# Scan states kept in PSUM in place of the decays, and read there by the product with C

### What is the reference?

```python
x = x + 0.5 * L0_ffn(layernorm(x))
x = x + L0_attn(layernorm(x))
x = x + 0.5 * L0_ffn(layernorm(x))
x = x + 0.5 * L1_ffn(layernorm(x))       # 8 experts
x = x + L1_attn(layernorm(x))
x = x + 0.5 * L1_ffn(layernorm(x))

# inside L1_attn: CHUNK = 32, d = 256 channels, n = 16 states
A = -jnp.exp(A_log)
dA = jnp.exp(jnp.einsum('bld,dn->bldn', delta, A))
dBu = jnp.einsum('bld,bln,bld->bldn', delta, Bm, u)
...
def step(carry, inp):                     # over the tokens of a chunk
    a, bu, c = inp
    carry = a * carry + bu
    y = jnp.einsum('bkdn,bkn->bkd', carry, c)
    return (carry, y)
init = jnp.zeros((Bsz, nc, d_inner, n_state), x.dtype)
_, ys = jax.lax.scan(step, init, (dA_c, dBu_c, C_c))
y = y * jax.nn.silu(res)
return y @ W_out.T + b_out
```

### Which lines change?

In the steps whose product DVE makes, the scan writes its states over the decays it reads, in dA (PSUM). The product with C reads them there and writes hs (SBUF). As the states have then taken the place of the zeros, DVE waits for its product and sets the first column of each of the 32 chunks (16 in each half) to zero again, and ScalarE's exponentials of the step after it wait for that (dA_zero) and not for the scan of their own half. The wait for TensorE's sum of two steps before moves from the scan to the product. In every fourth step, the one whose product GpSimd makes, all is as before. The letters of ORDER are new for every engine; the number of pieces of each thread is not.

```diff
...
@@ -356,6 +356,7 @@
         dbu_r = signal("dbu_r", STEPS)
         hs_r = signal("hs_r", 2 * STEPS)
         hc_pool, hc_dve = sem("hc_pool"), sem("hc_dve")
+        dA_zero = sem("dA_zero")
         sum_ps = signal("sum_ps", STEPS)
         yg_r = signal("yg_r", IC)
 
@@ -662,9 +663,11 @@
                 ch.add(ins)
                 ch.wait()
 
-            for r in range(2):
-                starts = dA[:, r * SEQ:(r + 1) * SEQ].rearrange("p (c t) -> p c t", t=CHUNK)[:, :, 0:1]
-                step(dve.memset(starts, 0.0))
+            def starts(a):
+
+                return a.rearrange("p (c t) -> p c t", t=CHUNK)[:, :, 0:1]
+
+            step(dve.memset(starts(dA[:, :]), 0.0))
             dve.wait_ge(pool_const, 2)
 
             def quantized(k, w, less):
@@ -930,23 +933,27 @@
                         for k in range(PAIRS):
                             s = c * PAIRS + k
                             j = i * STEPS + s
+                            by_gpsimd, _, by_dve = with_c(j)
                             for r in range(2):
                                 yield True
                                 dve.wait_ge(dA_r.sem, 2 * j + r + 1)
                                 if r == 0:
                                     dve.wait_ge(dbu_r.sem, j + 1)
-                                    if j >= 2:
+                                    if j >= 2 and by_gpsimd:
                                         dve.wait_ge(sum_ps.sem, j - 2 + 1)
                                 half = slice(r * SEQ, (r + 1) * SEQ)
-                                dve.tensor_tensor_scan(out=hs[:, j % 2, half], data0=dA[:, half],
-                                                       data1=dbu[:, j % 2, half], initial=0.0,
-                                                       op0=ALU.mult, op1=ALU.add).then_inc(hs_r.sem, 1)
-                            if not with_c(j)[0]:
+                                h = hs[:, j % 2, half] if by_gpsimd else dA[:, half]
+                                dve.tensor_tensor_scan(out=h, data0=dA[:, half], data1=dbu[:, j % 2, half],
+                                                       initial=0.0, op0=ALU.mult, op1=ALU.add).then_inc(hs_r.sem, 1)
+                            if not by_gpsimd:
                                 yield True
                                 dve.wait_ge(hs_r.sem, 2 * (j + 1))
-                                h = hs[:, j % 2, :]
-                                dve.tensor_tensor(out=h, in0=h, in1=bcast[:, j % SLOTS, 1, :],
+                                if j >= 2:
+                                    dve.wait_ge(sum_ps.sem, j - 2 + 1)
+                                dve.tensor_tensor(out=hs[:, j % 2, :], in0=dA[:, :], in1=bcast[:, j % SLOTS, 1, :],
                                                   op=ALU.mult).then_inc(hc_dve, 1)
+                                dve.wait_ge(hc_dve, by_dve)
+                                dve.memset(starts(dA[:, :]), 0.0).then_inc(dA_zero, 1)
                         yield True
                         dve.wait_ge(sum_ps.sem, j + 1)
                         dve.wait_ge(g4_r.sem, g4_r.at(i, 1))
@@ -1171,7 +1178,11 @@
                                 act.wait_ge(delta_r.sem, delta_r.at(i, 1))
                             table(ACT.Exp)
                             if j >= 2:
-                                act.wait_ge(hs_r.sem, j - 1)
+                                by_gpsimd, _, by_dve = with_c(j // 2 - 1)
+                                if by_gpsimd:
+                                    act.wait_ge(hs_r.sem, j - 1)
+                                else:
+                                    act.wait_ge(dA_zero, by_dve)
                             dst = dA[:, n % 2 * SEQ:(n % 2 + 1) * SEQ].rearrange("p (k t) -> p k t", t=CHUNK)[:, :, 1:]
                             src = delta[:, i % 2, c, :].rearrange("p (k t) -> p k t", t=CHUNK)[:, :, 1:]
                             act.activation(out=dst, in_=src, func=ACT.Exp,
```

The orders of the engines, cut to one line of DVE's:

```diff
 ORDER = {
...
     "DVE":
...
-        "SSASSSSSSSBSBSASSSSSSSSFSSFASSBBSSBSBSBAASSSSAASSSBSSSBSSAAASSSSSSSBSSSBSASSSSSSSBSSSASSSSAASSSSSBSS"
...
+        "SBSSSASSSSSSSFAFASSBBSBSBSSSBSSSSSSSAABSSAASSSBSSSBSSSSSAAASSSBSSSSSSSSASSSBSSSSSASSSSSSSBSSSAASSSS"
...
```

More of the change, by code:

```diff
@@ L39 @@
     "SP":
-        "AGGGABBBBABBBBGGGBBBBBBGAGGBBBBBBBBBBBBGBGGBBABBGBBBBBGGBBBBABBGBGGBDBBBGBBBBBGGBBBBBBGGGBBDBABBGGGB"
-        "BBBBBBBBBBGBBBGGBBBDGBBBBBBBBGGBBBBBGBGGBBBDGBBBBBBBBBGGBBBBBBBGBBBBBBBBGGBBBDBBBBBBBGBBBBBGGDGGGDD",
+        "AAGGGBBBBABBBGGGBBBBBBGBGGABBBBBBBBBBBBBGGGBBABGBBGGBBBBBBBBBBDBGGGBABBBGBBBBBBBGGBBBBBBGGGBDBBABGBB"
+        "BBGGBBBBBBBBGGGBDBBBBGBBBBBBGGBBBBBGGGBDBBBBGBBBBBBBGGBBBBBBBBBBGBBBBBBBGGBBBBDBBBBBBGBGGBBDBBDGGGD",
     "Pool":
-        "FFFFFFFFAFAFFFFFBFBAAFFFAFFAFASSASSFSFSSSFAAFFSSSSBSBFSAFSFSASSSFASFASSSFSASSFBSFBSASSASAFSFSFASASSF"
@@ L44 @@
-        "SFSASASFSFSFBASBASFSSFSFSBSABASSFSFSASASFSSSSASFBFAASSBSASSSBSABAFSSFSFSSAASFFSSSBASBFSSFAASSFASSSSF"
-        "SSASSSFBFSSBAASAFSFSSSASSSASSFSSASBSBSASASSBSBSAASASSSSSASSASSSASSBSBSASSSSASASSSSASSSASSBSBSASSSASS"
-        "SSSSSSSSSSSSABBABBBB",
+        "FFFFFFFFFAFAFFFFFBBAAFFFAFAAFSSFSASSSSFFSSSSFSAFAFBSBASAFSSFFSSSASFFASSBSBSFASSAFSFSSSSAAFSFSFASASSF"
+        "SFSABSSBASSSFASAFSFSBSBSASFASSFSFASASSSFSFASSASFSSAFBSFSBASSSSBSBASFASSFSFASASSSSSAFSFBBASSFSAFASFSS"
+        "SBSBAASFSSFSFASASFFSSSASSFAASSBSBASSSSBSBAASSSSSASASSSSASSSASSSBSBASSASSSSSSASASSSSSASSASASSBSBASSSS"
@@ L47 @@
+        "SSSSSSBSBSSSSSAABBBB",
     "DVE":
[L48 to L51, removed]
-        "SSASSSSSSSBSBSASSSSSSSSFSSFASSBBSSBSBSBAASSSSAASSSBSSSBSSAAASSSSSSSBSSSBSASSSSSSSBSSSASSSSAASSSSSBSS"
@@ L53 @@
-        "SBSASSSSSSSAASSSBSSSSSSSSSBSASSSSSBSSSASSSSSBSSSASASSSSSBSSSSSSSASSSSSSSASSSSSSSSSBBSSSSSSSSSSSBSSSS"
-        "AABBBBBAABBBBBB",
-    "ACT":
[L56 to L62, removed]
@@ L63 @@
-    "PE":
[L64 to L69, removed]
+        "FFFFAFAAFFFFFFFFFFAFAFAFBBBBFFFFBAFFFAFAAFFSSSSFSSFSSSSAAFFSSBBSSBSBSSSSSSFFAFSBSSSSAAASSSSFSFFSSSBS"
@@ new lines @@
+        "SSASSSBBFBFSSFSSSFSABSSSSSSFSFASSSSFSSSSSSAASSAASSBSFFFSSSSBSAAASSBFBFSSSSFFSSSSABSSSBBSSBBSSSASSSSF"
+        "SFASSFSSSBSSSAASSASASSFSFSSSSFBSSAAASSFSSSFSSSFFSSBABSSSBSSSASSFSSSFASSSSFBSBSBSBSSBSSSAASSSBSSSAASS"
+        "SFBSSFBFSSSAAASBFSSSBSSSSSFSSSASSFFSSSSSSBSBBABSFBSFASFSSSSSSSSAABSSSAABSSSSFSFFSSSSSAAASSBFSFSFFSBS"
+        "SBSSSASSSSSSSFAFASSBBSBSBSSSBSSSSSSSAABSSAASSSBSSSBSSSSSAAASSSSBSSSSSSSSASSSBSSSSSASSSSSSSBSSSAASSSS"
+        "SBSSSSSSBSSSSSAAASSSSBSSSSSSSSASSSBSSSSSSSSASAASSSBSSSBSSSSSBASSSBSSSBSSSSSASSSSSSSBSSSBSSBSSSBSSSBS"
@@ new lines @@
+        "SSSSSAABAABBBBB",
+    "ACT":
+        "FFFFFFFFFFFFFFFFFFFFFFAFAFFAFAFFFAAAFFFFFBBFFFFBFFFFAAAFAAAFAAFFAFFFFAAASSAFAFAFSFSAFSSASSAAFSSFFFSS"
+        "FFFFSSBSSBAFAFSSABAFAFSSAFFFFAASSSASAFSSAFASSFAFSSAFAASSABAAFBFSSFFBFFFFSSSSSSAASSAFASSAFSSAFFFAFFFS"
+        "SASSAAAFASSFAFAFAFASSSSABASSFAFABAASASFFFASASASSBFFFSSSSBBASASSFASFAASBSAFFFFFFASSASASSSAASSAFFAFFAS"
+        "SFAASSASSAAAAFAFSSFFAFFFFASSAASSSSBSSBASAFSABAFSSASSFFSSABFBFFFSSABSSSASAASSAAFFAFFSSAAFASSSSASSAAAS"
+        "SAABABSSSASFAFAFFBFFFFSSASASFAFSASSBSABSSAAFFBFFFFSASASSSASAFASSFAFFSSAFAAAFSFSSASFFAASSAASASFFFFABS"
+        "AASSBSAABASSAASSSSBSBSAABSSASASASSASSASSAAAASSSSASSAASASAASSAASSAASSBBSSSSBSSSSAASSASSASSASSSSAAAASS"
+        "SSASSAASSAASSAASSSASAABSSBAASSBASSSASASSASSSSSSSSBABSSSSSBSSSSSSSSSBBAAABAAAABBB",
@@ new lines @@
+    "PE":
+        "FFFFFAFFFFFFFFFFFFFFFFFFFAFAFAFAFFFFFABAFFBBBFBBFBBFFFFFFFFAFAAFAAFAFFAFFFAFFAFAFASFASABSFASFBFBFSBF"
+        "BBFFFFFBSBSAFSAFAASAFFBAFFFFFASASAFSFASBFASBBABFABABSSFBFFFSFFFFFSASASASAFASFBFAFAFFSFFFASABAASAFBFA"
+        "FSBABAFBASASFBSABABFAFSABFBBSBSFFFFFBSBBASAFASASAFBFFFAFFASFFASAASASABFFAFSAASAFASASFBFABFFASBAFFFFS"
+        "FBSSBBSABAFBABASBAFBSSBFABFSBFFFAFFSBASABASABAFFAFSBASABASSASAFBABASBAFSFSBBFFBFFFFFBBSABAFASABASBSA"
+        "FAFFBSFFFFAFASASASFABFAFSBAFAAFSBFASBASASFAFBFFAFFFSBBBSBAABSABABSBSBABSABASASABASABASSAASASASASABAS"
+        "ABASBSBSBASBSASASSABASBASSAASASASSABASABASABSSBABASABSBAAASSBSBSBSSBABSBSBBSSBSBSBSSBABBAAAABAABBBBB"
```

### What does the profiler show before the change?

The page is one execution under the profiler, slowest core; times in us unless marked ns, Lnnn a source line. Parts: engine busy times, 40 slices in busy tenths (PEclk is TensorE's granted clock), DMA queues, the critical chain, the costliest instruction groups (busy, mean ns, idle before and its releaser), DMA issues.

```text
span 1185.8 us, 11316 instructions
## 1 busy us (share of the span) xinstructions
PE 991.9 (84%) x3604; PEld 495.5 (42%) x3604; DVE 812.6 (69%) x1469; ACT 655.2 (55%) x1021; POOL 724.9 (61%) x572
## 2 busy tenths in 40 slices
PE   5558896998998899989999889979997867876885
PEld 4435363535354435545346455433543333332331
DVE  3222314768768776797788878887788788899651
ACT  3234556755766657567675677568544544543231
POOL 2122245566768766777678487777776777886322
PEclk8667896898999889989998998979998888988896
DMA  4002004444345534364636444634665664755420
GB/s 115 9 1 81 1 7 135 140 170 183 135 143 165 193 115 178 116 227 152 214 129 231 178 145 142 252 105 159 241 242 156 204 212 156 261 203 201 150 93 18
DMA packets 55715, 176.60 MB, mean 149 GB/s; under 512 B 7332, under 2 KB 17896, under 8 KB 51560
## 3 DMA queue, kind: packets, MB, share of 16 engines
q1 hardware_dynamic: 55656, 175.89, 43.2%
HBM read 172.99 MB, written 2.88 MB: 148 GB/s over the span
## 4 chain that ended last, share of the span: by engine, by line
PE 49%; DVE 19%; POOL 14%; ACT 9%; issue 4%; DMA 3%; SPq 1%; POOLq 0%; DVEq 0%; ACTq 0%
PE yp L1441 11%; DVE hs L941 6%; PE mp L1325 4%; PE fp L1233 4%; PE fp L1239 4%; PE mp L1335 4%; POOL dbu L650 4%; PE fp L1218 3%; PE pp L1364 3%; DMA bcast<-held 3%; PE pp L1299 3%; POOL hs L634 2%; PE pp L1294 2%; DVE hs L948 2%; ACT L970 2%
## 5 line engine op out<-in xcount | busy, mean ns | idle before, releaser
L650 POOL TENSOR_TENSOR dbu<-du,bcast 128x1024 f32<-128x1024 f32 x128 | 327.0, 2558 | 120.7 <-DMA bcast<-held 74.5
L941 DVE TENSOR_TENSOR_SCAN hs<-dA,dbu 128x512 f32<-128x512 f32 x256 | 301.8, 1208 | 87.6 <-ACT dA L1177 35.2
L1441 PE MATMUL yp<-hs,ident 128*128 128x512 f32 x512 | 278.6, 676 | 45.5 <-DVE hs L948 35.0
L1177 ACT ACTIVATE dA<-delta,mA 128x496 f32<-128x496 f32 x256 | 169.5, 672 | 139.4 <-DVE hs L941 137.4
L1441 PEld LDWEIGHTS yp<-hs,ident 128*128 128x128 f32 x512 | 100.8, 211 | 176.4 <-issue 104.8
L948 DVE TENSOR_TENSOR hs<-hs,bcast 128x1024 f32<-128x1024 f32 x96 | 148.7, 1549 | 2.8
L876 DVE SCALAR_TENSOR_TENSOR he<-mp,vectors,he 128x512 f32<-128x512 f32 x128 | 89.8, 741 | 32.2 <-PE mp L1325 30.7
L1325 PE MATMUL mp<-cont,w_e 64*128 64x512 f32 x256 | 90.1, 705 | 12.4 <-DVE he L876 9.7
L970 ACT ACT_TABLE_LOAD x76 | 97.5, 1283 | 1.4
L634 POOL TENSOR_TENSOR hs<-hs,bcast 128x1024 f32<-128x1024 f32 x32 | 76.4, 2388 | 19.1 <-DVE hs L941 19.0
L1218 PE MATMUL fp<-f_zT,w 128*128 128x512 f32 x128 | 70.2, 679 | 4.0 <-ACT f_zT L992 3.8
(11 more groups left out here) (213 smaller groups left out, 1537.0 us busy)
## 6 DMA issues: line engine op xcount, KB each, us to landing
bcast<-held SPq DMA_DIRECT2D x128, 1024.0 KB, 5.4
he<-gates SPq DMA_DIRECT2D x32, 1024.0 KB, 6.8
xin<-L_attn_x SPq DMA_DIRECT2D x8, 256.0 KB, 3.1
out<-xo SPq DMA_DIRECT2D x8, 256.0 KB, 2.3
held<-bc SPq DMA_DIRECT2D x8, 64.0 KB, 2.8
he<-conv_wT SPq DMA_DIRECT2D x1, 384.0 KB
w<-w1T SPq DMA_DIRECT2D x1, 256.0 KB, 3.2
he<-w2T SPq DMA_DIRECT2D x1, 256.0 KB, 3.7
```

The source lines that it names most:

```text
L650: pool.tensor_tensor(out=dbu[:, j % 2, :].rearrange("p (r t) -> p r t", r=2), in0=d, in1=b_n, op=ALU.mult).then_inc(dbu_r.sem, 1)
L941: dve.tensor_tensor_scan(out=hs[:, j % 2, half], data0=dA[:, half], data1=dbu[:, j % 2, half], initial=0.0, op0=ALU.mult, op1=ALU.add).the ...
L1177: act.activation(out=dst, in_=src, func=ACT.Exp, scale=mA[:, c, n:n + 1]).then_inc(dA_r.sem, 1)
L1441: last = pe.matmul(yp[:, :], lhsT=ident[:, :], rhs=hs[:, j % 2, r * SEQ:(r + 1) * SEQ], start=(k == 0 and r == 0), stop=(k == PAIRS - 1 an ...
```

### How fast was the old version?

| | |
|---|---|
| profiled execution | 1187.56 us, span 1185.8 us |
| granted TensorE clock, mean | 0.88 |
| busy in the span: TensorE, DVE, GpSimd, ScalarE | 84%, 69%, 61%, 55% |
| DVE busy, in all / two-state scans (256) / product with C (96) | 812.6 / 301.8 / 148.7 us |
| one DVE product with C, shortest / median / longest | 1191 / 1226 / 3285 ns |
| one GpSimd product for dbu, shortest / median / longest | 2338 / 2355 / 3363 ns |
| DVE idle before a scan, ended by ScalarE's dA / TensorE's sum / GpSimd's dbu | 35.2 / 26.9 / 15.9 us |
| ScalarE idle before dA, ended by a scan | 137.4 us |
| DVE busy between 900 and 1050 us | 127.8 of 150 us |
| chain that ended last: TensorE, DVE, GpSimd, ScalarE | 49%, 19%, 14%, 9% |

### What was predicted before the run?

No single engine was taken to bound the stage: DVE, GpSimd and TensorE wait on one another in fixed order. About 22 us gained less 14 us exposed is 8 us less: 1183 us, range 1155 to 1217 us.

### Faster or slower?

The edit cost 0.96% of the run time.

The changed kernel takes 1205.0 us against 1194.9 us (medians of 26 and 25 runs); the ratio is 1.0096, 95% interval 1.0077 to 1.0115. The kernel is about 1% slower, where 1183 us was forecast. The profiled execution took 1205.47 us, with a span of 1203.7 us and a granted clock of 0.875. For the run of the new order alone, further down, only three of four times are used: the execution that was profiled fell into a disturbed state (1662.8 us at a granted clock of 0.544), so no row of its trace is read.

A forecast was written before the change was run, and what follows sets the result against it.

The forecast's parts named there:

- The quiet product: DVE's product with C, reading PSUM, loses nothing to GpSimd: 29 us of DVE less, perhaps 15 us of GpSimd's dbu product.
- The reset: On DVE after its product: 96 resets of 32 columns at 0.15 us each cost 14 us; scans stay at 1.21 us.
- The size of the new wait: On 96 steps ScalarE's exponential and some handover stand between reset and next scan: 0.9 us each, 86 us in all.
- What hiding the wait costs: The new order puts part of DVE's 360 us of other work into the gap; a sixth, 14 us, stays exposed.
- What the savings are worth: Half of the 30 us saved on DVE and GpSimd, and of some smaller stalls, comes through: about 22 us gained.
- The way to the other side: Most runs of DVE's scan steps cannot fill the gap: half of 86 us exposed, 1219 us; slower by over 2%: 0.20.

### Why was the prediction wrong?

The main cause of the loss is the new order of the engines' work, which the prediction entered at nothing: the program of before, with only its order replaced by the new one, became 4.3% slower, some 50 us. Reading the states from PSUM gave back 41 us of it, and about 10 us of loss remain.

The order hides a second cost. dA, the one PSUM buffer of the decays, goes back to ScalarE only after product and reset, so that the exponential can stand between two scan steps. On the old order this is dear: the program of before with nothing added but ScalarE's wait for the product took 1304.2 us against 1194.6 us, 110 us more. The whole change on that order took 1286.3 us, and 1196.7 us when each half was multiplied and handed back as soon as it was scanned. On the new order the same wait costs nothing that the runs resolve (ratio to before 1.0438 with it, 1.0431 without it). That the order costs its 50 us because it hides the wait is not shown.

Point by point:

- *The quiet product.* Forecast: a DVE product that reads PSUM loses nothing to GpSimd, 29 us of DVE less, and perhaps 15 us of GpSimd. DVE's part held: its product went from 1549 to 1222 ns, 96 x 0.327 = 31 us. GpSimd's was larger than forecast: its product for dbu went from 2558 to 2367 ns, 128 x 0.191 = 24 us. The Trainium skill, "SBUF — State Buffer", section "Who interferes with whom", states that a DVE instruction with two SBUF inputs contends with a GpSimd instruction that reads SBUF. This trace agrees: the product that overlapped GpSimd's took 2.97 us before and 1.23 us in the kernel after.
- *The reset.* Forecast 0.15 us each, 14 us; measured 85 ns, 8 us. The scans stayed at 1.21 us, as forecast.
- *The size of the new wait.* Forecast 0.9 us on each of 96 steps, 86 us in all. For one step this was right: back to back a step takes 4.51 us where it took 3.51. The sum was too low: on the old order the wait alone costs 110 us. The whole change costs 92 us there, as the savings come off.
- *What hiding the wait costs.* This is the step that failed: "DVE has some 360 us of other work, and the new order puts part of it there", with a sixth of the 86 us, 14 us, as the price. The new order does hide the wait, at least as well as forecast (adding the wait to it moved the time by no more than a few us), but it makes other work wait: it alone costs some 50 us, and the sum had no term for it. With the new order and the wait together, which takes the same time, only 3.6 us are lost ahead of the first scan; the rest is idle time of DVE among the scan steps, where its waits for the first layer grew from 53.1 us to 80.9 us and those for ScalarE's decays from 35.2 to 67.6 us. Which engine's letters cost the time, and whether an order exists that hides the wait for less, was not tried.
- *What the savings are worth.* Forecast: half of 30 us and some smaller stalls, 22 us. The PSUM operands, with the reset and the later wait for TensorE's sum that belong to them, gave 18 us on the old order (1304.2 less 1286.3) and 41 us on the new one, some 4 us of it from that later wait (with it put back before the scan the kernel took 1209.0 us). So this term was half of what it should have been on the order that was used; on another order the same saving of busy time was worth another sum.
- *The way to the other side.* It named the exposed exponential as what could make the kernel slower, 1219 us at half exposure, as most runs of scan steps have nothing to put into the gap. On the old order that is what happens, and with more than full exposure. It is not what made the measured kernel slower, whose order hides the wait. That 1205 us lies between the forecast and this figure bears out neither.

The measured terms, 50 us for the order less 41 us for the PSUM operands, give the 10 us of loss. That is bookkeeping and no test, as both are read from one chain of runs that leads from the kernel before to the changed one.

### What carries over to other kernels?

Before a stage writes its result over its own input, ask who refills that buffer and what the refill ran beside: here 31 us of busy time on DVE were bought with a wait that cost 110 us on the order that was there. If the buffer must be shared, hand it back in parts as each part is done; that took back 90 of 92 us. It cost 35 us of DVE's busy time, as much as the change had saved, and the kernel ended level with the one before (ratio 1.0027, 0.9996 to 1.0059). When a change comes with a new fixed order, run the old program on the new order and the new program on the old: each alone lost 4 to 8% here, together 1%, and neither number could be read from the busy times.

### What did the runs show of the hardware?

- A DVE product with two SBUF operands holds GpSimd up as well as the other way round. In the kernel before, GpSimd's product for dbu that started at 995.96 us, 0.11 us after DVE's product, took 3.32 us where the median is 2355 ns, and DVE's took 1.22. With both operands in SBUF, on the new order, GpSimd's dbu took 2685 ns on average, and with one in PSUM 2367 ns; its busy time over the whole kernel fell from 732.7 to 667.4 us.
- A scan that writes over its own PSUM input takes as long as one that writes SBUF: 1214 and 1209 ns.
- The handovers between engines were short beside the work. In the changed program on the old order it was, from the end of the reset to the start of the exponential 1062.57 - 1062.54 = 0.03 us, and from the exponential's start to the next scan's 0.71 us, of which the exponential ran for 0.68. The price of the hand-back was the exponential itself, the reset and the wait of the reset for the product.
- Two products of 512 columns that read PSUM took 692 ns each against 1222 ns for one of 1024, so a split costs 0.16 us, and two resets of 16 columns took 72 ns each against 85 ns for one of 32.
